# Two 4-byte float pieces instead of three bf16 ones, and four of eight tiles fetched by matmuls, in a graph network on one Trainium2 core

## The chip, the core and the metric

The kernel runs on one core of a Trainium2 chip (trn2). The core has TensorE (PE in the profile; PEld is its weight load), VectorE (DVE), ScalarE (ACT), GpSimd (POOL) and SyncE (SP), which run side by side and wait for each other by semaphores. DMAs are issued from the SP, ACT and POOL queues. The metric is device time of one execution in microseconds (us).

## The reference

Two parts, on 3125 nodes with 64 features and 100,000 edges with 16 features each. The first is a message layer; `ssp` is softplus minus log 2:

```python
g   = einsum('pr,fr->pf', f_ij, W_att)          # filter of an edge: 16 -> 64
x_j = ssp(ssp(x) @ W_j.T + b_j)
msg = x_j[idx_j] * g                            # a row of x_j per edge, times its filter
m   = x_i + segment_sum(msg, idx_i)             # summed at the other end of the edge
# three residual blocks on m, then x = layernorm(x + ...)
```

The second is two attention layers over the same edges, each of which is computed here as dense attention over 3125 x 3125 scores, biased by the logarithm of how many edges join two nodes; then another layer norm.

## The kernel before, in words

The 100,000 edges are laid out as 784 columns of 128 edges. Eight columns ("tiles") are one group, so there are 98 groups. For each group:

- **POOL** gathers rows of `x_j` from memory, 128 rows of 64 per indirect DMA (line 477), into `nodes_and_gaps` (`gx`, two buffers). It also adds the edges of a group four groups back (`BEHIND = 4`) to a table of edge counts in memory, 128 single elements per accumulating indirect DMA (line 486). A round is four tiles: four scatters, then the gathers of these four tiles. Before a round the queue waits until all scatters of the round before have landed (`count_added`). The first four groups have no scatters, and POOL's fifth group waits until all 50 clearing DMAs of the count table have landed (`counts_cleared`). The last four groups' scatters (32) follow the loop.
- Two of the eight tiles, `FETCHED = (3, 7)`, are not gathered. Their rows are fetched by PE: VectorE makes a one-hot of the target numbers (`match_target`, line 912; the numbers come by a broadcast DMA that ACT issues, line 343), PE multiplies it with a table of all `x_j` rows (`fetch_rows`, line 1292) into PSUM, and VectorE takes the right fifth of each row in five steps (`take_fifth`, lines 931 and 934).
- PE turns the edge features (line 1278), ACT copies them (line 610), and PE multiplies them with `W_att` in float32 (`filters`, line 1283).
- VectorE multiplies rows and filters (`messages`, line 952). A float32 message is split into three bf16 pieces whose sum is the message: ACT rounds (line 624), VectorE subtracts (962), ACT rounds (626), VectorE subtracts (967).
- The sum by source node is a matmul. A source number is split into a fifth (0 to 4) and a place in it (0 to 624). VectorE makes a one-hot of the place (`match_low`, line 940, 632 columns) and spreads the pieces over the five fifths, each time scaled by 1 or 0 (line 974, four fifths; ACT does the last, line 633). PE multiplies (`sum_tile`, line 1303): five blocks of places by three pieces, 15 matmuls of 320 columns per tile.
- VectorE counts equal edges (`match`, line 889, once per tile for the next group), with small copies around it (871 to 905, 946, 947).

The order on each engine is written out by hand; DVE's is `compute`, PE's is the last `edge_group`, ACT's is the first one. Semaphores only hold an engine back where data or buffers need it. After the 98 groups come the dense layers and the attention (lines from 1042 on), which the change touches only in where their score slots lie.

Of the kernel before, what the change touches and what calls it, by code (L numbers as in the profile page):

```python
# [7 lines left out]
F = 64  # L8
# [50 lines left out]
FETCHED = (G // 2 - 1, G - 1)  # L59
# [5 lines left out]
PIECES = 3  # L65
VHI = HI - 1
# [10 lines left out]
def build(nc, x, src, dst, edge_attr, W_att, W_i, b_i, W_j, b_j, W_v, b_v, rd_W, rd_b, rr_W, rr_b, gate,  # L77
          wq1, bq1, wk1, bk1, wv1, bv1, ws1, bs1, wq2, bq2, wk2, bk2, wv2, bv2, ws2, bs2, out):
    f32 = mybir.dt.float32
    f16 = mybir.dt.float16  # L80
# [16 lines left out]
    with ctx:  # L97
# [13 lines left out]
        T = sb("scores", SLOTS * HEADS * D)  # L111
# [33 lines left out]
        XJ = T[:, 1200:1200 + HC]  # L145
        XJn = grid(T, NT + 1, 3000, F, P)
# [3 lines left out]
        at = [5000]  # L150
# [14 lines left out]
        fT = taken(EP)  # L165
        Wblk = taken(G * F)
        low = hTt[:, HC:HC + (2 * ROUND - 1) * EP]
        low_pairs = taken((2 * ROUND - 1) * EP // 2)
        lowh = PS[:, 5, :].bitcast(bf16)[:, 0:(2 * ROUND - 1) * EP]
        ranked = taken16(2 * ROUND * EP, bf16).rearrange("p (s c) -> p s c", s=2)  # L170
        target_oh = taken16(NF * 5 * EP, bf16).rearrange("p (c e) -> p c e", c=NF * 5)[0:P]
        target_rows = [t[0:P, 0:NF * 5 * EP // 2].bitcast(f16) for t in (Rt, MBt)]
        target_cut = taken16(NF * 5 * EP, f16).rearrange("p (f c e) -> p f c e", f=NF, c=5)[0:NG]
        target_hi = Vt[:, HC:HC + NF * NG]
        target_lo = Vt[:, HC + NF * NG:HC + 2 * NF * NG]
        hi_matches = Vt[:, HC + 2 * NF * NG:HC + (2 + HI) * NF * NG]
        key_rows = [taken(G * EP) for _ in range(2)]
# [5 lines left out]
        iota_i = taken(LOW).bitcast(i32)  # L183
        iota_h = taken16(LOW, f16)
        msg, left = (Ht[:, u * G * F:(u + 1) * G * F] for u in range(2))
        pieces = taken16(PIECES * G * F, bf16).rearrange("p (i c) -> p i c", i=PIECES)
        onehot = taken16(G * LOW, bf16).rearrange("p (s c) -> p s c", s=G)
        spread = taken16(G * PIECES * HI * F, bf16).rearrange("p (s i h f) -> p s i h f", s=G, i=PIECES, h=HI)
        last_fifth = spread[:, :, :, HI - 1, :]
        src_i = taken(EJ).bitcast(i32)  # L190
        dst_o = take(EJ)
        dst_i = T[:, dst_o:dst_o + EJ].bitcast(i32)
        hi_all, lo_all, key_all, trash_all = (taken(EJ) for _ in range(4))
        at[0] = max(at[0], 11600)
        cnt_all = taken(EJ)
        cidx_all = taken(EJ).bitcast(i32)
        assert at[0] <= SLOTS * HEADS * D, at[0]
# [3 lines left out]
        def col(n):  # L201
# [4 lines left out]
        moved, weight, los, keyc = (col(G) for _ in range(4))  # L206
        hi_is = col(HI * G).rearrange("p (k s) -> p k s", k=HI)
# [6 lines left out]
        hi_now = col(NF * HI)  # L214
        lane_i = col(1).bitcast(i32)
        lane = col(1)
        rest = XJ[0:P, 0:NT * F].rearrange("p (h c f) -> p c h f", h=HI, c=5)
        rows_f32 = XJn[:, 0:NT, :].rearrange("p (h c) f -> p c h f", c=5)
        third = PIECES * HI * F // 2
        table = [t[0:P, HC + third * j:HC + third * j + third].bitcast(bf16).rearrange("p (i h f) -> p i h f", i=PIECES, h=HI)  # L220
                 for t, n in ((qTt, 3), (kTt, 2)) for j in range(n)]
        rows_out = PS[:, 7, EP:EP + HI * F]
        keys_at = [PS[0:KB, 5 + j // 4, (j % 4) * EP:(j % 4 + 1) * EP] for j in range(EJ // KB)]
        targets_at = [PS[0:NG, 7, (f + 1) * EP:(f + 2) * EP] for f in range(NF)]
        both_targets = PS[0:NG, 7, EP:(NF + 1) * EP].rearrange("p (f e) -> p f e", f=NF)
# [4 lines left out]
        Ts = T[0:P, :].rearrange("p (s h d) -> p s h d", s=SLOTS, h=HEADS)  # L230
# [13 lines left out]
        lnsum, lnvar = T[0:P, 9000:9000 + NT], T[0:P, 9100:9100 + NT]  # L244
        lnsq = grid(T, NT, 10000, F, P)
        osum, ovar = T[0:MW, 9000:9000 + ON], T[0:MW, 9100:9100 + ON]
        osq = grid(T, ON, 10000, F, MW)
# [93 lines left out]
        def load_targets(eng, g, u):  # L341

            eng.dma_start(target_rows[u].rearrange("p (o c) -> p o c", o=1),
                          target_dram[bass.ds(g, 1), :].unsqueeze(0).to_broadcast([P, 1, NF * 5 * EP])).then_inc(sem(f"targets_loaded{u}"), 16)
# [106 lines left out]
        def _(pool):  # L451
# [77 lines left out]
            for g in range(2 * CH):  # L529
                pool.wait_ge(sem("max_spread"), g + 1)  # L530
                for i in range(NT):
# [7 lines left out]
                    if not by_vector(g, i):  # L539
                        t = Ts[:, (g * NT + i) % SLOTS]  # L540
                        nc.gpsimd.tensor_tensor(t, t, MB, ALU.subtract).then_inc(sem("shifted"), 1)  # L541
# [14 lines left out]
        def _(act):  # L556
# [50 lines left out]
            def copy_fT(g):  # L607
                act.wait_ge(sem("fT_in_psum"), g + 1)
                act.wait_ge(sem("g_in_psum"), g)
                nc.scalar.activation(fT, PS[:, 7, 0:EP], ACT.Copy).then_inc(sem("fT_copied"), 1)  # L610

            copy_fT(0)
            for c in range(5):
                nc.scalar.activation(table[c][:, 0], rows_f32[:, c], ACT.Copy).then_inc(sem("table_first"), 1)
            act.wait_ge(sem("table_rest"), 5)
            for c in range(5):
                nc.scalar.activation(table[c][:, 1], rest[:, c], ACT.Copy).then_inc(sem("table_second"), 1)
# [3 lines left out]
            def edge_group(g, last):  # L621

                act.wait_ge(sem("messages"), g + 1)
                nc.scalar.activation(pieces[:, 0, :], msg, ACT.Copy).then_inc(sem("piece1"), 1)  # L624
                act.wait_ge(sem("left1"), g + 1)
                nc.scalar.activation(pieces[:, 1, :], left, ACT.Copy).then_inc(sem("piece2"), 1)
                act.wait_ge(sem("piece3"), g + 1)
                for s in range(G):
                    if s == 2 and not last:
# [925 lines left out]
```

## Time and profile before

| | |
|---|---|
| time, median of 3 runs | 3558.01 us (3557.75 to 3563.06) |
| span of the profiled execution, first to last instruction | 3562.4 us |
| busy: PE / DVE / POOL / ACT | 89% / 81% / 75% / 28% |
| granted TensorE clock, mean share of full speed | 0.958 |
| the edge groups with scatters, on POOL's queue | 155 to 2324 us |

The profiled execution is one execution; its span is 4.4 us above the median of the runs, and a time of its own around that span is not listed. Busy shares are means over stages with different limits, so the argument goes by stages. In the trace, a row of the timeline has a start, a length, the engine, the line, the operation with output and inputs, a count, and in brackets the idle time before it and what ended it. Instructions of an engine overlap a little, so what one costs in a row of many is the distance of the starts, not its length.

### The profile page before, as it was taken

To read this page: it belongs to the slowest core of one execution; us is meant where nothing else is said; L and a number is where in the kernel's file an instruction comes from. 1 tells how busy PE (TensorE), PEld (TensorE's weight loads), DVE (VectorE), ACT (ScalarE), POOL (GpSimd) and SP (SyncE) were. 2 spreads that over 40 slices of the span, in tenths; PEclk is the share of its full clock that TensorE was granted. 3 is DMA by queue.
4 is the path that set the end of the run, shared out by engine and by line. 5 is a ranking of instruction groups with operands and counts; after the bars stand their busy time and mean duration, and the time that the engine had idled before them with its cause. 6 is when DMAs were issued, how large, how long until landed. Compare 5 with 4: busy or idle time off the path is not lost.

```text
span 3562.4 us, 64347 instructions
## 1 busy us (share of the span) xinstructions
PE 3187.2 (89%) x20040; PEld 1823.5 (51%) x20040; DVE 2896.8 (81%) x8886; ACT 999.1 (28%) x1689; POOL 2663.7 (75%) x1764
## 2 busy tenths in 40 slices
PE   4899999999999999999999999976788888899996
PEld 3566666666666666666666666642222222322222
DVE  6688888888888888888888888868677775877886
ACT  3111111111111111111111111133455554233433
POOL 2288888888888888888888888861787888476874
PEclk7999999999999999999999999987899999999998
DMA  8633333333333333333333333315545452232320
GB/s 311 247 49 50 45 44 50 50 50 49 50 44 45 49 50 50 49 50 46 44 49 50 50 49 50 39 2 151 151 127 150 129 151 75 78 89 76 89 64 9
DMA packets 265753, 271.38 MB, mean 76 GB/s; under 512 B 145252, under 2 KB 224717, under 8 KB 265673
## 3 DMA queue, kind: packets, MB, share of 16 engines
q1 hardware_dynamic: 90905, 163.09, 15.3%
q0 software_dynamic: 131712, 19.76, 12.7%
q10 hardware_dynamic: 43056, 87.49, 8.0%
q8 instruction: 47, 0.77, 0.1%
q14 instruction: 33, 0.27, 0.0%
HBM read 189.11 MB, written 81.07 MB: 76 GB/s over the span
## 4 chain that ended last, share of the span: by engine, by line
POOL 47%; PE 19%; issue 17%; DVE 6%; DMA 5%; ACT 3%; SPq 3%; POOLq 1%; DVEq 0%
POOL edge_counts L486 27%; POOL nodes_and_gaps L477 14%; PE PS L1404 6%; PE PS L1427 6%; DMA edge_counts<-small 4%; POOL scores L541 4%; PE PS L1436 3%; SPq L366 2%; POOL counts_and_logs L524 1%; DVE scores L1142 1%; DVE PS L1153 1%; DVE counts_and_logs L1128 1%; PE PS L1416 1%; DMA edge_counts<-counts_and_logs 1%; ACT scores L729 1%
## 5 line engine op out<-in xcount | busy, mean ns | idle before, releaser
L1303 PE MATMUL PS<-scores 128*128 128x320 bf16 x11760 | 1707.2, 303 | 132.5 <-DVE scores L974 69.1
L1303 PEld LDWEIGHTS PS<-scores 128*128 128x128 bf16 x11760 | 1156.9, 99 | 664.4 <-DVE scores L974 160.5
L486 POOL DMA_INDIRECT edge_counts<-small x752 | 1211.6, 1611 | 282.0 <-issue 282.0
L541 POOL TENSOR_TENSOR scores<-scores,max_of_targets 125x896 f32<-125x896 f32 x335 | 701.5, 2140 | 191.4 <-ACT max_of_targets L724 142.0
L477 POOL DMA_INDIRECT nodes_and_gaps<-xj_rows,small x588 | 580.9, 988 | 242.4 <-issue 162.8
L974 DVE TENSOR_SCALAR scores<-scores,small 128x192 bf16<-128x192 bf16 x3136 | 748.2, 304 | 3.5
L889 DVE SCALAR_TENSOR_TENSOR scores<-scores,small,PS 128x512 bf16<-128x512 f32 x784 | 573.0, 731 | 0.0
L1142 DVE TENSOR_TENSOR scores<-PS,counts_and_logs 125x896 f32<-125x896 f32 x350 | 377.8, 1082 | 204.0 <-PE PS L1404 76.9
L624 ACT ACTIVATE scores<-nodes_and_gaps 128x512 bf16<-128x512 f32 x98 | 61.7, 630 | 1403.6 <-DVE nodes_and_gaps L952 929.8
L729 ACT ACTIVATE scores<-scores 125x896 f32<-125x896 f32 x350 | 329.9, 948 | 372.8 <-POOL scores L541 365.9
L1404 PE MATMUL PS<-q_features,k_features 64*125 64x448 f32 x1400 | 371.1, 612 | 68.0 <-DVE scores L1142 65.1
L1427 PE MATMUL PS<-scores,v_nodes 125*64 125x448 f32 x1400 | 348.5, 582 | 42.2 <-ACT scores L729 37.9
L1153 DVE TENSOR_TENSOR PS<-PS,scores 125x896 f32<-125x896 f32 x322 | 350.8, 1089 | 0.0
L633 ACT ACTIVATE scores<-scores,small 128x192 bf16<-128x192 bf16 x784 | 290.7, 443 | 90.0 <-DVE scores L967 73.8
L940 DVE TENSOR_SCALAR scores<-scores,small 128x632 bf16<-128x632 f16 x784 | 300.9, 404 | 0.0
L1292 PE MATMUL PS<-q_features,scores 125*128 125x320 bf16 x1764 | 278.4, 301 | 17.0 <-issue 11.1
L1404 PEld LDWEIGHTS PS<-q_features,k_features 64*125 64x125 f32 x1400 | 111.5, 191 | 324.2 <-DVE scores L1142 200.3
L934 DVE SCALAR_TENSOR_TENSOR nodes_and_gaps<-PS,small,nodes_and_gaps 128x64 f32<-128x64 f32 x784 | 212.7, 271 | 8.1
L1292 PEld LDWEIGHTS PS<-q_features,scores 125*128 125x128 bf16 x1764 | 171.3, 98 | 92.8 <-issue 18.6
L1427 PEld LDWEIGHTS PS<-scores,v_nodes 125*64 125x64 f32 x1400 | 71.9, 137 | 270.3 <-issue 135.9
L931 DVE TENSOR_SCALAR nodes_and_gaps<-PS,small 128x64 f32<-128x64 f32 x196 | 54.0, 275 | 183.6 <-PE PS L1292 95.9
L1292 PE MATMUL PS<-k_features,scores 125*128 125x320 bf16 x1176 | 195.3, 301 | 0.0
(192 smaller groups left out, 2124.0 us busy)
## 6 DMA issues: line engine op xcount, KB each, us to landing
counts_and_logs<-edge_counts SPq DMA_DIRECT2D x70, 980.0 KB
scores<-tile_keys ACTq DMA_DIRECT2D x96, 512.0 KB
edge_counts<-counts_and_logs SPq DMA_DIRECT2D x50, 766.0 KB
edge_counts<-counts_and_logs SPq DMA_DIRECT2D x35, 980.0 KB
running_max<-fetch_targets ACTq DMA_DIRECT2D x48, 312.5 KB
max_of_targets<-fetch_targets ACTq DMA_DIRECT2D x48, 312.5 KB
edge_counts<-small POOLq DMA_INDIRECT x752
nodes_and_gaps<-xj_rows,small POOLq DMA_INDIRECT x588
```

What stands on the lines that cost most here:

```text
L477: pool.indirect_dma_start(gx[u][:, s * F:(s + 1) * F], None, xj_dram, bass.IndirectOffsetOnAxis(ap=dcur[u][:, s:s + 1], axis=0)).then_inc( ...
L486: pool.indirect_dma_start(cnt_dram, bass.IndirectOffsetOnAxis(ap=index[:, s:s + 1], axis=0), value[:, s:s + 1], None, compute_op=ALU.add). ...
L541: nc.gpsimd.tensor_tensor(t, t, MB, ALU.subtract).then_inc(sem("shifted"), 1)
L729: nc.scalar.activation(t, t, ACT.Exp).then_inc(sem("weighed"), 1)
L889: nc.vector.scalar_tensor_tensor(ranked[:, s % 2, :], key_rows[u][:, r * ROUND * EP:(r + 1) * ROUND * EP], keyc[:, s:s + 1], lowh[:, EP * ...
L974: nc.vector.tensor_scalar(spread[:, s, :, h, :], pieces[:, :, s * F:(s + 1) * F], hi_is[:, h, s:s + 1], None, ALU.mult).then_inc(sem("tile ...
L1142: nc.vector.tensor_tensor(Ts[:, n % SLOTS], score_slot[slot_of(g, i)], C5[k % CBUFS][:, i % QN].unsqueeze(1).to_broadcast([P, HEADS, D]), ...
L1153: nc.vector.tensor_tensor(RM if i == NT - 1 else RP, RP, Ts[:, n % SLOTS], ALU.max).then_inc(sem("max_run"), 1)
L1292: ins = nc.tensor.matmul(rows_out, target_oh[:, 5 * f + c, :], table[c][:, i].rearrange("p h f -> p (h f)"), start=c == 0 and i == 0, stop ...
L1303: ins = nc.tensor.matmul(PS[:, b, 0:HI * F], onehot[:, s, b * P:b * P + 128], spread[:, s, i].rearrange("p h f -> p (h f)"), start=first a ...
L1404: ins = nc.tensor.matmul(score_slot[slot_of(g, i)][:, h, :], kT[q, i * P:(i + 1) * P], qT[q, c * D:(c + 1) * D], start=True, stop=True)
L1427: nc.tensor.matmul(AO[F * h:F * h + F, :], V[:, i, h, :], Ts[:, n % SLOTS, h, :], start=i == 0, stop=i == NT - 1, skip_group_check=True)
```

## The change

- `PIECES = 2`. The message is split into two float32r values (4 bytes): ACT writes the first, rounded by the write (`high_piece`), VectorE the second by one subtraction (`low_piece`). The table of `x_j` rows is split alike. One-hots, spread pieces and table are float32r, so each of these matmuls has 4-byte operands. A sum takes 10 matmuls per tile, a fetch 10 per fetched tile.
- `FETCHED = (2, 3, 6, 7)`: four tiles are fetched by PE, four gathered by POOL.
- All five fifths are spread by ACT (`BY_SCALAR`), none by VectorE: 40 ACT instructions of 128 x (2 x 64) per group.
- On VectorE the takes stand between other work; `stage_los`, `stage_fifths`, `keep_counts`, `move_earlier` are moved to the end of the group before, and the final step of the counts' index (`index_counts`) behind the next group's message.
- The features are turned in PSUM bank 6 (the filter's), before tile 1; the filter stands before tile 5; fetches before tiles 0, 2, 4 and 5. Targets come by two broadcast DMAs a group, issued with the keys' before ACT's tile 1; features' before tile 3.
- The one-hots, table and pieces get tensors of their own that share memory with the late score slots.

```diff
-FETCHED = (G // 2 - 1, G - 1)
+FETCHED = (2, 3, 6, 7)
+FETCHED_AT = (0, 2, 4, 5)
+TURNED_AT = 1
+FILTERED_AT = 5
+FEATURES_AT = 3
+EDGES_AT = 1
-PIECES = 3
-VHI = HI - 1
+PIECES = 2
+BY_VECTOR = ()
+BY_SCALAR = (0, 1, 2, 3, 4)
...
+            TOt = below("target_onehots", 2 * 5 * EP)
+            TBt = below("row_table", 5 * PIECES * HI * F)
+            EOt = below("source_onehots", G * LOW)
+            ESt = below("spread_pieces", G * PIECES * HI * F)
...
-            def edge_group(g, last):
+            def edge_group(g, u, late=False, last=False, edges=True):
                 act.wait_ge(sem("messages"), g + 1)
-                nc.scalar.activation(pieces[:, 0, :], msg, ACT.Copy).then_inc(sem("piece1"), 1)
-                act.wait_ge(sem("left1"), g + 1)
-                nc.scalar.activation(pieces[:, 1, :], left, ACT.Copy).then_inc(sem("piece2"), 1)
-                act.wait_ge(sem("piece3"), g + 1)
+                if not isinstance(g, int) or g:
+                    act.wait_ge(sem("spread_by_scalar"), len(BY_SCALAR) * G * g)
+                nc.scalar.activation(pieces[:, 0, :].bitcast(f32r), msg, ACT.Copy).then_inc(sem("high_piece"), 1)
+                act.wait_ge(sem("low_piece"), g + 1)
                 for s in range(G):
+                    if s == EDGES_AT and edges:
+                        act.wait_ge(sem("target_matched"), NF * (g + 1))
+                        load_targets(act, g + 2, u)
+                        act.wait_ge(sem("matched"), G * (g + 1))
+                        load_keys(act, g + 2, u)
+                    if s == FEATURES_AT and not last:
                         copy_fT(g + 1)
+                        if not late:
+                            load_features(act, g + 3, 1 - u)
                     if not isinstance(g, int) or g:
                         act.wait_ge(sem("tile_summed"), G * (g - 1) + s + 1)
-                    nc.scalar.activation(last_fifth[:, s], pieces[:, :, s * F:(s + 1) * F], ACT.Copy, scale=hi_is[:, VHI, s:s + 1]
-                                         ).then_inc(sem("last_fifth_spread"), 1)
+                    for h in BY_SCALAR:
+                        nc.scalar.activation(spread_pieces[:, s, :, h, :], pieces[:, :, s * F:(s + 1) * F], ACT.Copy, scale=hi_is[u][:, h, s:s + 1]
+                                             ).then_inc(sem("spread_by_scalar"), 1)
...
+                for f, s in enumerate(FETCHED):
+                    nc.vector.tensor_copy(lo[:, :, f], dstf_all[:, s:EJ:G]).then_inc(sem("vector_chain"), 1)
...
             def compute(g, u, k, first, counts, last, end):
...
+                match_low(g, 0, u, first)
                 dve.wait_ge(sem("messages"), g + 1)
+                dve.wait_ge(sem("high_piece"), g + 1)
+                nc.vector.tensor_tensor(pieces[:, 1, :].bitcast(f32r), msg, pieces[:, 0, :], ALU.subtract).then_inc(sem("low_piece"), 1)
+                match_low(g, 1, u, first)
...
+                match_and_spread(1)
+                fifth(0, 0)
+                match_target(g + 1, 1, 1 - u, k + u)
+                fifth(0, 1)
+                match_low(g, 3, u, first)
+                fifth(0, 2)
+                fifth(0, 3)
+                fifth(0, 4)
...
+                match_and_spread(7)
+                fifth(3, 0)
+                stage_los(g + 1, 1 - u)
+                fifth(3, 1)
+                stage_fifths(g + 1, 1 - u)
+                fifth(3, 2)
+                keep_counts(g + 1)
+                fifth(3, 3)
+                move_earlier(g + 1)
+                fifth(3, 4)
...
             def fetch_rows(g, f):
                 pe.wait_ge(sem("target_matched"), NF * g + f + 1)
-                pe.wait_ge(sem("fT_copied"), g + 1)
                 pe.wait_ge(sem("rows_taken"), HI * (NF * g + f))
...
             def edge_group(g, u, k, first, last):
                 for s in range(G):
+                    if s == TURNED_AT and not last:
+                        turn_features(g + 1, 1 - u, k + u)
+                    if s == FILTERED_AT and not last:
+                        filters(g + 1)
+                    for f in range(NF):
+                        if FETCHED_AT[f] == s and not last:
+                            fetch_rows(g + 1, f)
                     sum_tile(g, s, first)
```

How the instructions then stand. First POOL, in its loop over the groups with scatters; `edge_counts` is the count table, `nodes_and_gaps` holds the gathered rows. One group before:

```order
L486 DMA edge_counts<-small 9804800x1 x4
L477 DMA nodes_and_gaps<-xj_rows,small 128x64 x3
L484 REGISTER_ALU
L486 DMA edge_counts<-small 9804800x1 x4
L477 DMA nodes_and_gaps<-xj_rows,small 128x64 x3
L491 REGISTER_ALU
L493 ISA
```

The same group of the changed kernel:

```order
L513 DMA edge_counts<-small 9804800x1 x4
L504 DMA nodes_and_gaps<-xj_rows,small 128x64 x2
L511 REGISTER_ALU
L513 DMA edge_counts<-small 9804800x1 x4
L504 DMA nodes_and_gaps<-xj_rows,small 128x64 x2
L518 REGISTER_ALU
L520 ISA
```

The scatters are the same eight; between the rounds stand two gathers instead of three.

Then ACT, one of its first groups; `scores` and `spread_pieces` are the pieces, `tile_keys`, `fetch_targets` and `in_edge_attr` what the DMAs bring. Before:

```order
L624 ACTIVATE scores<-nodes_and_gaps 128x512
L626 ACTIVATE scores<-nodes_and_gaps 128x512
L633 ACTIVATE scores<-scores,small 128x3x64 x2
L610 ACTIVATE scores<-PS 128x128
L633 ACTIVATE scores<-scores,small 128x3x64 x6
L337 DMA scores<-tile_keys 128x1024
L343 DMA max_of_targets<-fetch_targets 125x1280
L333 DMA scores<-in_edge_attr_dram 32x128
L333 DMA scores<-in_edge_attr_dram 96x128
```

And of the changed kernel:

```order
L650 ACTIVATE scores<-nodes_and_gaps 128x512
L665 ACTIVATE spread_pieces<-scores,h_features 128x2x64 x5
L370 DMA v_nodes<-fetch_targets 125x1280
L370 DMA scores<-fetch_targets 125x1280
L361 DMA nodes_and_gaps<-tile_keys 128x1024
L665 ACTIVATE spread_pieces<-scores,h_features 128x2x64 x10
L637 ACTIVATE counts_and_logs<-PS 128x128
L357 DMA scores<-in_edge_attr_dram 32x128
L357 DMA scores<-in_edge_attr_dram 96x128
L665 ACTIVATE spread_pieces<-scores,h_features 128x2x64 x25
```

Eight spreads become 40, one of the two wide copies goes, and the DMAs, which stood behind the last spread, are issued between spreads; there are five instead of four.

## Rows read from the trace of the kernel before

**Rows 1.** The page, the chain that ended last, shares of the span by engine.

```profile
POOL 47%; PE 19%; issue 17%; DVE 6%; DMA 5%; ACT 3%; SPq 3%; POOLq 1%; DVEq 0%
```

**Rows 2.** Groups by line, 600 to 2300 us: count | busy us, mean ns | idle before.

```profile
L486 POOL DMA_INDIRECT edge_counts<-small x589 | 949.6, 1612 | 179.6 <-issue 179.6
...
L477 POOL DMA_INDIRECT nodes_and_gaps<-xj_rows,small x443 | 437.1, 987 | 135.1 <-issue 124.7 <-DMA edge_counts<-small 10.4
...
L952 DVE TENSOR_TENSOR nodes_and_gaps<-nodes_and_gaps,PS 128x512 f32<-128x512 f32 x73 | 50.3, 689 | 26.0 <-remote 23.8
```

**Rows 3.** Timeline, POOL: first scatter, last gather, one of the closing scatters.

```profile
155.01 1.63 POOL L486 DMA_INDIRECT edge_counts<-small  x1 [53.09 <-issue]
...
2323.10 0.95 POOL L477 DMA_INDIRECT nodes_and_gaps<-xj_rows,small  x1 [0.30 <-issue]
...
2336.14 1.55 POOL L486 DMA_INDIRECT edge_counts<-scores  x1 [2.24 <-DMA edge_counts<-scores]
```

**Rows 4.** Timeline, DVE, before POOL's scatters begin: the messages of two groups.

```profile
114.97 0.68 DVE L952 TENSOR_TENSOR nodes_and_gaps<-nodes_and_gaps,PS 128x512 f32<-128x512 f32 x1
...
136.38 0.68 DVE L952 TENSOR_TENSOR nodes_and_gaps<-nodes_and_gaps,PS 128x512 f32<-128x512 f32 x1
```

**Rows 5.** Chain of waits, 1628 to 1670 us: a round's last scatter until it landed.

```profile
1637.48 3.14 DMA edge_counts<-small
```

**Rows 6.** Timeline, POOL: the next round's first scatter.

```profile
1643.24 1.63 POOL L486 DMA_INDIRECT edge_counts<-small  x1 [0.30 <-issue]
```

**Rows 7.** Timeline, PE: bf16 sums, the float32 filter, then dense float32 matmuls.

```profile
1515.74 1.02 PE L1283 MATMUL PS<-scores 128*128 128x512 f32 x2
1516.60 6.28 PE L1303 MATMUL PS<-scores 128*128 128x320 bf16 x45
...
2364.06 2.90 PE L1346 MATMUL PS<-k_features,dense_weights 128*128 128x325 f32 x10
...
2429.35 6.14 PE L1374 MATMUL PS<-layer_weights,h_features 64*125 64x128 f32 x50
```

**Rows 8.** Timeline, DVE: conversions at the start, then a stretch of one group.

```profile
7.23 0.49 DVE L827 CAST scores<-scores 128x632 f16<-128x632 int32 x1
...
24.36 0.98 DVE L837 SCALAR_TENSOR_TENSOR scores<-scores 128x784 f32<-128x784 f32 x1
...
1509.57 0.59 DVE L934 SCALAR_TENSOR_TENSOR nodes_and_gaps<-PS,small,nodes_and_gaps 128x64 f32<-128x64 f32 x2
...
1511.80 0.73 DVE L889 SCALAR_TENSOR_TENSOR scores<-scores,small,PS 128x512 bf16<-128x512 f32 x1
...
1512.45 0.38 DVE L940 TENSOR_SCALAR scores<-scores,small 128x632 bf16<-128x632 f16 x1
1512.75 0.84 DVE L974 TENSOR_SCALAR scores<-scores,small 128x192 bf16<-128x192 bf16 x4
1513.51 0.73 DVE L889 SCALAR_TENSOR_TENSOR scores<-scores,small,PS 128x512 bf16<-128x512 f32 x1
```

**Rows 9.** Timeline, ACT and its queue: a wide copy, two feature DMAs, eight spreads.

```profile
12.75 1.56 ACT L573 ACTIVATE v_nodes<-counts_and_logs 128x1625 f32<-128x1625 f32 x1
...
1505.88 1.49 ACTq L333 DMA_DIRECT2D scores<-in_edge_attr_dram  x2
...
2330.22 2.87 ACT L633 ACTIVATE scores<-scores,small 128x192 bf16<-128x192 bf16 x8 [0.83 <-DVE scores L967]
```

**Rows 10.** Timeline, DVE and ACT: the last group, its sums' end, the first logarithms.

```profile
2326.57 0.69 DVE L952 TENSOR_TENSOR nodes_and_gaps<-nodes_and_gaps,PS 128x512 f32<-128x512 f32 x1 [0.85 <-DMA nodes_and_gaps<-xj_rows,small]
...
2347.75 0.11 DVE L1042 MEMSET counts_and_logs<- 125x64 f32 x1 [10.23 <-PE PS L1303]
...
2430.08 4.02 ACT L700 ACTIVATE counts_and_logs<-counts_and_logs 125x2240 f32<-125x2240 f32 x2
```

**Rows 11.** Timeline, DVE, the `ssp` at 31 us; the page, GB/s in 40 slices.

```profile
31.42 1.85 DVE L808 SCALAR_TENSOR_TENSOR scores<-q_features,v_nodes 128x1625 f32<-128x1625 f32 x1 [0.21 <-ACT v_nodes L577]
...
GB/s 311 247 49 50 45 44 50 50 50 49 50 44 45 49 50 50 49 50 46 44 49 50 50 49 50 39 2 151 151 127 150 129 151 75 78 89 76 89 64 9
```

More of the change, by code:

```diff
@@ L64 @@
 LOW = LO + 7
-PIECES = 3
-VHI = HI - 1
+PIECES = 2
+BY_VECTOR = ()
+BY_SCALAR = (0, 1, 2, 3, 4)
+EARLY_SLOTS = 11
 BEHIND = 4
@@ L79, in build @@
     f32 = mybir.dt.float32
+    f32r = mybir.dt.float32r
     f16 = mybir.dt.float16
@@ L204, in col @@
             return small[:, sc[0] - n:sc[0]]
-        moved, weight, los, keyc = (col(G) for _ in range(4))
-        hi_is = col(HI * G).rearrange("p (k s) -> p k s", k=HI)
+        moved, weight, keyc = (col(G) for _ in range(3))
+        staged = hTt[:, HC + (2 * ROUND - 1) * EP:HC + (2 * ROUND - 1) * EP + 2 * (HI + 1) * G]
+        los = [staged[:, u * G:(u + 1) * G] for u in range(2)]
+        hi_is = [staged[:, (2 + u * HI) * G:(2 + u * HI + HI) * G].rearrange("p (k s) -> p k s", k=HI) for u in range(2)]
         hi_k = col(HI * G).rearrange("p (k s) -> p k s", k=HI)
@@ L609, in copy_fT @@
                 act.wait_ge(sem("g_in_psum"), g)
-                nc.scalar.activation(fT, PS[:, 7, 0:EP], ACT.Copy).then_inc(sem("fT_copied"), 1)
+                nc.scalar.activation(fT, PS[:, 6, 0:EP], ACT.Copy).then_inc(sem("fT_copied"), 1)
             copy_fT(0)
             for c in range(5):
[L614 to L617, printed above, removed]
+                nc.scalar.activation(table[:, c, 0], rows_f32[:, c], ACT.Copy).then_inc(sem("table_high"), 1)
@@ L653, in _ @@
             for u in range(4):
[L654 to L658 removed]
+                edge_group(NG - 4 + u, u % 2, late=u > 0, last=u == 3, edges=u < 2)
             for k in range(4):
@@ L956, in compute @@
                     stage_counts(g + 2 - BEHIND, u, counts)
+                index_counts(g)
+                if not end:
+                    stage_keys(g + 1)
                 dve.wait_ge(sem("rows_staged"), 2 * g + 2)
-                for s in range(2):
-                    match_low(g, s, first)
+                match_low(g, 0, u, first)
                 dve.wait_ge(sem("messages"), g + 1)
-                dve.wait_ge(sem("piece1"), g + 1)
-                nc.vector.tensor_tensor(left, msg, pieces[:, 0, :], ALU.subtract).then_inc(sem("left1"), 1)
@@ L987, in compute @@
-                if not end:
-                    index_counts(g + 1)
+                dve.wait_ge(sem("high_piece"), g + 1)
+                nc.vector.tensor_tensor(pieces[:, 1, :].bitcast(f32r), msg, pieces[:, 0, :], ALU.subtract).then_inc(sem("low_piece"), 1)
+                match_low(g, 1, u, first)
+                if end:
+                    dve.wait_ge(sem("low_piece"), g + 1)
+                    for s in range(G):
+                        spread(g, s, u, first)
+                        if s > 1:
+                            match_low(g, s, u, first)
+                    return
@@ new lines, in compute @@
+                match_target(g + 1, 2, 1 - u, k + u)
+                match_and_spread(3)
+                fifth(1, 0)
+                match_low(g, 4, u, first)
+                fifth(1, 1)
+                match_low(g, 5, u, first)
+                fifth(1, 2)
+                fifth(1, 3)
+                fifth(1, 4)
+                match_and_spread(4)
+                match_target(g + 1, 3, 1 - u, k + u)
+                match_and_spread(5)
+                fifth(2, 0)
+                match_low(g, 6, u, first)
@@ new lines, in compute @@
+                fifth(2, 1)
+                match_low(g, 7, u, first)
+                fifth(2, 2)
+                fifth(2, 3)
+                fifth(2, 4)
+                match_and_spread(6)
+                if not last:
+                    match_target(g + 2, 0, u, k + 1)
+                match_and_spread(7)
[5 more added lines that the diff above has]
+                keep_counts(g + 1)
@@ L1013, in _ @@
             dve.wait_ge(sem("bd_ready"), 2)
+            for f in range(2):
+                match_target(0, f, 0, 0)
             dve.wait_ge(sem("keys_out"), 2)
@@ L1019, in _ @@
                 match(0, s, 0)
-            index_counts(0)
+            stage_los(0, 0)
+            stage_fifths(0, 0)
+            keep_counts(0)
+            move_earlier(0)
             ssp(Z, M)
```

256 lines of the change are left out of this document (118 added, 138 removed).

## The prediction

> **What bounds the kernel now.** I read the chain that ended last first: by engine it is POOL that carries it, with 47% of the span and another 17% of "issue" between POOL's instructions [rows 1]. PE is busier over the whole span, but a mean over stages says nothing about which wait ends last. The groups by line give the reason. Between 600 and 2300 us a scatter takes 1.612 us and the idle time before it is 179.6 / 589 = 0.305; a gather takes 0.987 and 135.1 / 443 = 0.305 [rows 2]. One group is eight scatters and six gathers: 8 x 1.917 + 6 x 1.292 = 15.34 + 7.75 = 23.09 us. The timeline confirms it over the whole stage: from the first scatter at 155.01 to the end of the last gather at 2324.05 lie 94 groups, (2169.04 + 0.3) / 94 = 23.08 us each [rows 3]. So POOL never waits for anybody in this stage. It is a narrow bound, though. Before the scatters begin, VectorE's messages of two groups are 136.38 - 114.97 = 21.4 us apart [rows 4]; that is the pace of PE, VectorE and ACT among themselves. Taking work from POOL alone would gain at most 1.7 us a group; what counts is whether the rest falls below POOL's new time too.
>
> **POOL.** Two gathers less: 23.08 - 2 x 1.292 = 20.50 us a group, over 94 groups 94 x 2.584 = 242.9 us. What hides under the gathers is the landing of a round's last scatter, since the next round waits for it. It landed 3.14 us after its start [rows 5], and the next round began at 1643.24 - 1637.48 = 5.76 us [rows 6]. With two gathers it begins after 4.47, which is 1.33 us more than the landing needs. I take nothing for this wait; the upper bound stands with the rivals.
>
> **PE.** In place of 120 + 30 bf16 matmuls of 320 columns per group there are 80 for the sums and 40 for the fetches, all float32r. No row shows that type. The bounds are the nearest rows: bf16 at 6.28 / 45 = 0.140 us at most, and float32 at 2.90 / 10 = 0.290 for 325 columns, where a float32 product is two such instructions [rows 7]. I take 0.140, for two reasons. A float32 product costs four times a bf16 one (2 x 0.290 against 0.140), as a product of two halves by two halves would, and one rounded value is one half. And its 4-byte weights don't show: float32 instructions of 128 columns, each with a load of its own, follow at 6.14 / 50 = 0.123 us [rows 7], below 0.140. So 120 x 0.140 = 16.8, with filter and turning (1.02 + 0.3) 18.1 us at most.
>
> The Trainium skill speaks against this (TensorE: Matmul & The Clock Gate, The mechanism): a weight load overlaps running matmuls only where the row group differs, and here all use all rows; its estimate for a load, columns / 1.2 GHz, is 107 ns (LDWEIGHTS). By it a matmul would cost 0.25. The trace disagrees for bf16, whose loads vanish in 0.140, and for the 0.123 us stream; no row of before shows it for float32r.
>
> **VectorE.** Gone are 32 spreads, at (1513.51 - 1512.75) / 4 = 0.19 us each 6.1, and one wide subtraction. Per group there remain or come:
> - 8 matches, by the starts 1511.80 and 1512.45 at 0.65: 5.2 us [rows 8];
> - 12 one-hots (8 sources, 4 targets). A 16-bit one costs 0.30 (1512.45 to 1512.75). With 4-byte output the nearest row is the conversion of 632 columns between 4 and 2 bytes, 0.49 long; less the 0.08 by which the 0.38 us row overlaps its follower, 0.41. The other end is one column a cycle: 784 columns took 0.98, so 632 take 0.82, or 0.74 with the overlap. I take 0.41, the row with the same width: 4.9 us [rows 8];
> - 20 takes. Two back to back last 0.59, so a pair costs 0.32 and one with work between 0.19; six pairs in the new order: 6 x 0.32 + 14 x 0.19 = 4.6 [rows 8];
> - message and low piece, 0.69 each [rows 2]: 1.4; a dozen small instructions, at most 0.17 each: 2.0.
>
> Sum 18.1 us. The takes wait for PE's fetches. Followed through one group by these numbers, in us from the message: tile 0 is spread by 3.8, tiles 0 and 1 are summed by 6.9, fetch 1 ends at 8.3, and VectorE asks for it at 8.2; fetch 2 ends at 12.5, asked for at 12.1. With the semaphores' own time that is some 0.7 of waiting: 18.8 us.
>
> **ACT.** Eight spreads of 192 columns take 2.87, 0.36 each; a column costs at most 1.56 / 1625 = 0.00096 [rows 9], so 128 columns cost 0.36 - 64 x 0.00096 = 0.30. 40 x 0.30 = 12.0, about 1 for the other copies, and five DMA issues at 1.49 / 2 [rows 9], 3.7 at most: 16.7 us. That is more than three times the work of before and still under POOL's time; were it on the path, 12 us a group would show.
>
> So all three fall below 20.5, by 1.7 us at the least, and POOL stays the bound. The moved small copies lie on VectorE under POOL's cover and count nothing; VectorE's wait for the gathers grows instead. `index_counts` now runs behind the message, and the closing scatters wait for it: some 2 us, in POOL's tail beside the dense layers.
>
> **The two ends.** The last group has no POOL in it. Before, it ran from 2326.57 to 2347.75, 21.2 us [rows 10]. Now: message, high and low piece some 2.2, 40 spreads at 0.30, the last tile's ten matmuls 1.4: 15.6. Gain 5.6, if the logarithms at 2430.08 (they follow ACT's copies at once) find their counts in time; POOL's tail comes 2 us later and they want them 5.6 earlier, so 0 to 5.6. In the beginning the doubled `split_targets` and `target_cut` and four copies come ahead of the `ssp` at 31.42, which had only 0.21 us of slack [rows 11]. That is 5 x 196 + 5 x 256 + 4 x 98 = 2652 more columns, at 0.98 / 784 = 0.00125 us each [rows 8] 3.3, less the slack 3.1 us, all on the way to the clearing DMAs on which POOL's first scatter waits. In that phase, the first two slices, the DMAs move 311 and 247 GB/s [rows 11] and have no room: twice the target bytes, in the two first loads and the four groups that ACT loads for, is 6 x 0.31 = 1.9 MB more, about 6 us. Together +9, bounds 0 and 12.
>
> **Sum.** 3562.4 - 242.9 - 5.6 + 9 = 3322.9 us for this execution's span. The median of the runs is 4.4 below the span: **3318 us**.
>
> **Rivals.**
> - *VectorE or the take-fetch loop becomes the bound.* For it: 18.8 is close to 20.5, and rows_out is one buffer, so each fetch waits for the last take and each take for the fetch. At 21.5 a group, 1.58 x 94 = 148 gained: 3413. With one-hots at 0.74 VectorE needs 18.8 + 12 x 0.33 = 22.8: only 26 gained, 3535. Against: the conversion row.
> - *The scatter's landing takes the gathers' place.* Target and key broadcasts are now issued together, 1.1 MB. If one landing a group falls into them and takes twice its 3.14, the round waits 6.28 - 4.47 = 1.8 us: 94 x 1.8 = 170 of the gain, 3488. It decides above 4.47. Against: POOL shows no such wait now, with 0.8 MB bursts and 5.76.
> - *Slower: a float32r matmul at float32's pace.* At 0.290 a group is 120 x 0.290 + 1.3 = 36.1 us on PE, 13 more than now: 98 x 13 = 1274, 4830 us. Above (20.5 - 1.3) / 120 = 0.160 PE is the bound; above 0.182 the change loses. Serial weight loads have the same sign and a smaller size.
> - *VectorE holds POOL up less, or more.* A closing scatter, with VectorE mostly idle, takes 1.55 against 1.612 [rows 2, 3]: 8 x 0.06 = 0.5 us a group, 47 us to gain, 3271; as much to lose if it doubles, 3365.
>
> The Trainium skill has a rule for the last (SBUF — State Buffer, Who interferes with whom): a two-port VectorE instruction shuts GpSimd out of a shared port, and so from writing DMA descriptors. Here such instructions fall from 42 to 12 a group but get longer; the trace agrees as far as the 0.06 us go.
>
> **Chances.** POOL stays the bound, 3295 to 3345: 66%. VectorE or the loop: 16%, two thirds of it below 3425. Landings: 6%. Float32r slow: 7%. POOL faster than 3290: 3%; the rest nothing or unforeseen. For 8 in 10: 3290 to 3425. Faster by over 0.2% (7 us, what a measurement of this kernel can tell from no change): 0.91; within: 0.02; slower: 0.07.
>
> **What would show it.** POOL's scatters and gathers with 0.30 idle before each, a group 20.5 us long from about 164 us on; float32r rows 0.14 apart; one-hots of some 0.49 length; ACT's spreads 0.30 apart; VectorE's message waiting for gathers, not for PE. I am wrong if POOL's idle time grows: before a scatter that follows gathers it is the landing; before a round's beginning, with `targets_staged` late, it is VectorE; if PE has no idle time, it is float32r.

## The result and the profile after

The changed kernel takes 3698.08 us (median of 4 runs, 3696.72 to 3702.28) against 3558.03 for the kernel before beside it: a ratio of 1.0391, 95% interval 1.0376 to 1.0405. It is slower by 140 us; 3318 was predicted. The profiled execution spans 3700.5 us, 138.1 more than before's 3562.4.

The page, the shares of the chain that ended last and the scatters' group, which answer [rows 1]:

```profile
POOL 29%; DMA 27%; PE 18%; issue 13%; DVE 6%; SPq 3%; ACT 3%; POOLq 1%; DVEq 0%
...
L513 POOL DMA_INDIRECT edge_counts<-small x752 | 1204.5, 1602 | 645.7 <-DMA edge_counts<-small 394.1
```

DMA stood at 5% before and now carries 27%, and it is POOL's own scatters that POOL waits for. The groups by line, 600 to 2300 us, answer [rows 2]:

```profile
L513 POOL DMA_INDIRECT edge_counts<-small x555 | 890.2, 1604 | 443.1 <-DMA edge_counts<-small 295.0 <-issue 148.1
...
L504 POOL DMA_INDIRECT nodes_and_gaps<-xj_rows,small x278 | 282.1, 1015 | 84.7 <-issue 63.4 <-DMA edge_counts<-small 21.3
...
L1000 DVE TENSOR_TENSOR nodes_and_gaps<-nodes_and_gaps,PS 128x512 f32<-128x512 f32 x70 | 48.1, 687 | 267.4 <-DMA nodes_and_gaps<-xj_rows,small 267.4
```

Scatters last what they did (1.604 us), gathers too (1.015), and there are two gathers fewer. But 555 scatters are 69.4 groups, and 295.0 / 69.4 = 4.25 us of idle time a group end with a scatter's landing. VectorE waits for the gathers, so it isn't the bound. POOL's timeline shows where the wait stands; it answers [rows 3, 5, 6]:

```profile
166.48 1.63 POOL L513 DMA_INDIRECT edge_counts<-small  x1 [50.78 <-issue]
...
1518.70 1.55 POOL L513 DMA_INDIRECT edge_counts<-small  x1 [0.30 <-issue]
1520.56 1.04 POOL L504 DMA_INDIRECT nodes_and_gaps<-xj_rows,small  x1 [0.30 <-issue]
1521.90 0.98 POOL L504 DMA_INDIRECT nodes_and_gaps<-xj_rows,small  x1 [0.30 <-issue]
1527.02 1.83 POOL L513 DMA_INDIRECT edge_counts<-small  x1 [4.15 <-DMA edge_counts<-small]
...
2461.18 0.98 POOL L504 DMA_INDIRECT nodes_and_gaps<-xj_rows,small  x1 [0.30 <-issue]
```

The chain of waits gives the two landings of this group, of the second round's last scatter and then of the first's:

```profile
1508.53 2.98 DMA edge_counts<-small
...
1518.70 7.52 DMA edge_counts<-small
...
1526.26 0.76 issue
```

One takes 3 us, as before, the other 7.5, and two gathers cover 4.47. From the long landing's end at 1526.22 to the next scatter at 1527.02 another 0.80 us pass, nearly all of it the "issue" above, so this round starts 7.52 + 0.80 - 4.47 = 3.85 us later than without a wait. In the same stretch ACT issues its loads, right behind VectorE's message. The timeline of VectorE (the message), then of ACT's queue:

```profile
1514.28 0.69 DVE L1000 TENSOR_TENSOR nodes_and_gaps<-nodes_and_gaps,PS 128x512 f32<-128x512 f32 x1 [4.37 <-DMA nodes_and_gaps<-xj_rows,small]
...
1517.38 0.28 ACTq L370 DMA_DIRECT2D running_max<-fetch_targets  x1
...
1517.82 0.28 ACTq L370 DMA_DIRECT2D max_of_targets<-fetch_targets  x1
...
1518.33 0.36 ACTq L361 DMA_DIRECT2D counts_and_logs<-tile_keys  x1
```

The loads are issued 3.1 us after the message and the scatter starts 4.4 us after it. In the kernel before a group's message stood at 1496.69, a round's last scatters at 1498.97 and 1510.46, and ACT issued keys and targets at 1504.42 and 1505.01, about 8 us after the message and between the two landings. This is its timeline of VectorE, POOL and ACT's queue:

```profile
1496.69 0.69 DVE L952 TENSOR_TENSOR nodes_and_gaps<-nodes_and_gaps,PS 128x512 f32<-128x512 f32 x1 [1.42 <-remote]
...
1498.97 1.64 POOL L486 DMA_INDIRECT edge_counts<-small  x1 [0.31 <-issue]
...
1504.42 0.36 ACTq L337 DMA_DIRECT2D scores<-tile_keys  x1
...
1505.01 0.28 ACTq L343 DMA_DIRECT2D max_of_targets<-fetch_targets  x1
...
1510.46 1.57 POOL L486 DMA_INDIRECT edge_counts<-small  x1 [0.31 <-issue]
```

The account of the 138.1 us, from the two timelines: the first scatter comes 166.48 - 155.01 = 11.5 later; from it to the end of the last gather lie 2295.7 us against 2169.0, 126.6 more; from there to the first logarithms 3.7 less; the attention layers 3.7 more (1136.0 against 1132.3; the other runs here lie between 1129.4 and 1136.2, and I can't say why). A group takes 24.4 us: the 20.50 of the prediction and 4.25 - 0.30 = 3.95 of waiting.

### The profile page after: what moved, and what is told of

It is laid out like the page before. It is cut to its first block, busy times and chain, and to the rows that moved or that the text cites. A ratio compares the mean times of both kernels' runs of the same rounds, so it can differ in the third digit from the quotient of the medians.

```text
span 3700.5 us, 60329 instructions
## 1 busy us (share of the span) xinstructions
PE 3071.2 (83%) x17102; PEld 2260.2 (61%) x17102; DVE 2706.3 (73%) x6822; ACT 1827.6 (49%) x4722; POOL 2474.3 (67%) x1568
## 4 chain that ended last, share of the span: by engine, by line
POOL 29%; DMA 27%; PE 18%; issue 13%; DVE 6%; SPq 3%; ACT 3%; POOLq 1%; DVEq 0%
DMA edge_counts<-small 26%; POOL edge_counts L513 21%; PE PS L1491 6%; PE PS L1514 5%; PE PS L1523 3%; POOL nodes_and_gaps L504 3%; SPq L393 2%; POOL scores L568 2%; POOL late_scores L568 2%; POOL counts_and_logs L551 1%; DVE PS L1240 1%; DVE counts_and_logs L1215 1%; PE PS L1503 1%; DMA edge_counts<-counts_and_logs 1%; DVE late_scores L1229 1%
## 5 line engine op out<-in xcount | busy, mean ns | idle before, releaser
L1391 PE MATMUL PS<-spread_pieces,source_onehots 128*128 128x320 f32 x7840 | 1393.1, 337 | 355.9 <-ACT spread_pieces L665 219.2
L1391 PEld LDWEIGHTS PS<-spread_pieces,source_onehots 128*128 128x128 f32 x7840 | 1311.1, 210 | 387.5 <-ACT spread_pieces L665 374.3
L665 ACT ACTIVATE spread_pieces<-scores,h_features 128x128 fp32r<-128x128 f32 x3920 | 1179.2, 389 | 180.5 <-DVE scores L1012 107.3
L1379 PE MATMUL PS<-row_table,target_onehots 125*128 125x320 f32 x3920 | 658.5, 315 | 41.2 <-DVE nodes_and_gaps L970 20.3
L1379 PEld LDWEIGHTS PS<-row_table,target_onehots 125*128 125x128 f32 x3920 | 596.9, 191 | 124.0 <-DVE nodes_and_gaps L970 88.9
L568 POOL TENSOR_TENSOR late_scores<-late_scores,max_of_targets 125x896 f32<-125x896 f32 x199 | 418.3, 2141 | 103.2 <-ACT max_of_targets L741 79.3
L976 DVE TENSOR_SCALAR source_onehots<-scores,h_features 128x632 fp32r<-128x632 f16 x784 | 444.7, 568 | 3.2
L568 POOL TENSOR_TENSOR scores<-scores,max_of_targets 125x896 f32<-125x896 f32 x136 | 284.0, 2129 | 84.6 <-ACT max_of_targets L741 60.5
L908 DVE SCALAR_TENSOR_TENSOR counts_and_logs<-nodes_and_gaps,small,PS 128x512 bf16<-128x512 f32 x392 | 288.9, 737 | 0.0
L908 DVE SCALAR_TENSOR_TENSOR counts_and_logs<-counts_and_logs,small,PS 128x512 bf16<-128x512 f32 x392 | 288.8, 738 | 0.0
```

The lines of the kernel that those rows point to most:

```text
L665: nc.scalar.activation(spread_pieces[:, s, :, h, :], pieces[:, :, s * F:(s + 1) * F], ACT.Copy, scale=hi_is[u][:, h, s:s + 1]).then_inc(se ...
L908: nc.vector.scalar_tensor_tensor(ranked[:, s % 2, :], key_rows[u][:, r * ROUND * EP:(r + 1) * ROUND * EP], keyc[:, s:s + 1], lowh[:, EP * ...
L976: nc.vector.tensor_scalar(onehot[:, s, :], iota_h, los[u][:, s:s + 1], None, ALU.is_equal).then_inc(sem("low_matched"), 1)
L1379: ins = nc.tensor.matmul(rows_out, target_oh[:, f % 2, c * EP:(c + 1) * EP], table[:, c, i].rearrange("p h f -> p (h f)"), start=c == 0 an ...
L1391: ins = nc.tensor.matmul(PS[:, b, 0:HI * F], onehot[:, s, b * P:b * P + 128], spread_pieces[:, s, i].rearrange("p h f -> p (h f)"), start= ...
```

## The experiments

Theory L: the loads beside the scatter's landing make it long. Its rival C: PE, VectorE and ACT had become the bound, at a granted clock of 0.917 (before: 0.958), and POOL's wait only filled idle time.

**loads_tile3 and loads_tile4.** `EDGES_AT` is the tile of ACT's loop at which the loads stand.

```
-EDGES_AT = 1
+EDGES_AT = 3      (loads_tile4: 4)
```

> The changed kernel with the target and key loads issued at ACT's fourth tile (EDGES_AT = 3) instead of its second; nothing else. Theory L (the loads, issued 3.1 us after the message, fall on the landing of the first round's last scatter, started 4.4 us after the message): issued about 7 us after the message they begin when that scatter, alone, has landed at 7.5 us. The wait of some 4.2 us a group before the second round goes; at most 1.5 us a group comes back before the next group's first round. Time 3330 to 3480 us. Theory C (PE, VectorE and ACT among themselves have become the bound, at a granted clock of 0.917, and POOL's wait only takes up what would be idle anyway): the wait moves to another place on POOL and the time stays above 3650 us.

> The same with EDGES_AT = 4: loads issued some 8.7 us after the message, ending near 18 us. Theory L: the first round's landing is free, but the end of the loads reaches the second round's last scatter, started about 14.6 us after the message, so a wait of 0 to 2.5 us comes before the next group's first round; VectorE asks for the new targets some 17.5 us after the message and may wait for them 0 to 1 us. Time 3330 to 3560 us, and not under that of the loads at the fourth tile by more than 0.5%. Theory C: above 3650 us.

At tile 4: 3354.24 us, ratio to before 0.9417 (0.9393 to 0.9441). At tile 3: 3724.99, 1.0458 (1.0429 to 1.0486). The first lies in theory L's range; the second is a miss, and with it the 0.5% by which the two were to differ at most. ACT's timeline of loads_tile3 (its message is at 1504.87) and the landing from its chain of waits say why:

```profile
1507.21 1.57 ACT L665 ACTIVATE spread_pieces<-scores,h_features 128x128 fp32r<-128x128 f32 x5 [0.91 <-DVE scores L1012]
1508.44 0.28 ACTq L370 DMA_DIRECT2D v_nodes<-fetch_targets  x1
...
1509.28 7.93 DMA edge_counts<-small
```

Fifteen spreads stand ahead of the load in the program, but it is issued when five have begun: 3.6 us after the message, hardly later than at tile 1. At tile 4 the loads stand behind the feature copy at tile 3, which waits for PE; with the message at 1515.47 they are issued at 1523.04, 7.6 us after it:

```profile
1522.52 0.25 ACT L637 ACTIVATE counts_and_logs<-PS 128x128 f32<-128x128 f32 x1
1523.04 0.28 ACTq L370 DMA_DIRECT2D running_max<-fetch_targets  x1
```

POOL waits for a landing there no longer; what it waited for from 700 to 2200 us (us in total, times, longest):

```profile
POOL edge_counts L513 <- issue: 174.3, 568, 0.6
...
POOL edge_counts L513 <- DMA edge_counts<-small: 2.3, 2, 1.3
```

Rival C falls: with the loads out of the way the mean granted clock is 0.957, so the lower clock followed from the wait and did not cause it.

**gated_tile3** tests that reading of ACT's queue, that not the place but a wait sets the time of issue.

```
 if s == EDGES_AT and edges:              (EDGES_AT = 3)
+    act.wait_ge(sem("tile_summed"), G * g + 1)
     act.wait_ge(sem("target_matched"), NF * (g + 1))
```

> The changed kernel with the loads at ACT's fourth tile, as in the run loads_tile3, and one wait more ahead of them: until PE has summed this group's first tile. Theory S (ACT's queue issues a transfer as soon as it comes to it, some ten spreads before those ahead of it in the program have run; what sets its time is the wait in front of it, and loads_tile3 had none that held it): the loads are now issued 6 to 7.5 us after the message in place of 3.6, the first round's landing takes 3.1 us again, 3330 to 3420 us. Rival (loads_tile4 was fast for another reason than the time of issue, such as the order of features and targets on the queue): above 3650 us, as loads_tile3.

3358.28 us, 0.944 (0.9415 to 0.9465), with the loads 6.0 us after the message (1505.30 against 1499.34). Theory S holds: here the targets are ahead of the features again, as in loads_tile3, so their order is not what made loads_tile4 fast.

**before_early** makes the fault in the kernel before, by moving nothing but the loads.

```
 for s in range(G):
+    if s == 1 and u is not None:
+        load_edges(g + 2, u)
...
-edge_group(2 * k + u, False)
-load_edges(2 * k + u + 2, u)
+edge_group(2 * k + u, False, u)
```

> The kernel before, with its key and target loads (0.83 MB) issued at ACT's second spread instead of behind the last; nothing else. They then start some 4.5 us after the message, and the landing of the first round's last scatter (started 2.9 us after the message, landed alone at 6.0) falls among them. Theory L: that landing takes 6 to 8 us instead of 3.1, against 5.76 us of cover by three gathers, so a wait of 0.3 to 2.2 us a group appears that the kernel before doesn't have: 3585 to 3765 us. Rival (three gathers cover it, or the loads do not lengthen a landing): 3550 to 3565 us, with no wait before a round.

3692.55 us, 1.0364 (1.0338 to 1.0391). The chain of waits and POOL's timeline show a landing of 6.51 us and a wait behind three gathers:

```profile
1504.33 6.51 DMA edge_counts<-small
...
1511.64 1.62 POOL L486 DMA_INDIRECT edge_counts<-small  x1 [1.86 <-DMA edge_counts<-small]
```

From 700 to 2200 us the wait is 109.2 us in 62 groups, 1.76; less 0.30, by 94 groups, 137 us, and 130 are measured. So the place of the loads alone costs 130 us, even behind three gathers. (The 140 us of the change are a net of this kind of loss and of two gathers gained.)

**few_targets** asks for the bytes.

```
+m = 2 * n if isinstance(g, int) and g < 2 else 32
-eng.dma_start(t[0:P, o:o + n]...  target_dram[..., f * n:(f + 2) * n]...
+eng.dma_start(t[0:P, o:o + m // 2]...  target_dram[..., f * n:f * n + m]...
```

> The changed kernel with the loads where it has them, but of the targets of groups 2 to 97 only 32 of 1280 columns are brought (the rest of the targets stays that of the first two groups, so part of the fetch is left out of the computation). The burst falls from 1.14 to 0.5 MB and the number of transfers stays. Theory L, with the bytes in flight as the cause: the last scatter's landing falls from 7.5 us to under 6, the wait before the second round from 4.2 to under 1.8 us, time 3350 to 3520 us. Rival Q (the cause is the number of transfers or their place, or the scatter is slow for another reason than the bytes): the landing stays above 7 us and the time above 3650 us.

3320.49 us, 0.9318 (0.9295 to 0.9342): better than expected. The round begins 1521.18 - 1516.40 = 4.78 us after the last scatter, with 0.50 of idle time instead of 0.30; less the 0.80 from a landing to the next start, the landing took 4.0 by estimate:

```profile
1516.40 1.55 POOL L514 DMA_INDIRECT edge_counts<-small  x1 [0.30 <-issue]
...
1521.18 1.63 POOL L514 DMA_INDIRECT edge_counts<-small  x1 [0.50 <-issue]
```

This run leaves out most of the targets, so it isn't the change without its fault. That it lies on the 3318 of the prediction is partly luck: POOL takes 20.55 us a group, as predicted, but its first scatter stands at 153.98, 10 us ahead of the predicted 164.

**targets_early** leaves the targets and moves the keys.

```
     load_targets(act, g + 2, u)          (still at tile 1)
-    act.wait_ge(sem("matched"), G * (g + 1))
-    load_keys(act, g + 2, u)
+if s == 4 and edges:
+    act.wait_ge(sem("matched"), G * (g + 1))
+    load_keys(act, g + 2, u)
```

> The changed kernel with the targets (0.64 MB) where it issues them, at the second tile, and the keys (0.51 MB) at the fifth, behind the feature copy. Three landings so far: 3.1 us with no loads beside it, 6.5 with 0.83 MB (before_early), 7.5 with 1.14 MB; the keys alone left it short enough that the next round began 4.8 us after the scatter. If the bytes in flight set it: about 5.2 us here, so the next round starts some 1.5 us late, 3400 to 3540 us. Rival K (the keys are the heavy part, the targets slow nothing): under 3380 us. Rival T (the targets alone do it, whatever else is in flight): landing above 7 us, above 3620 us.

3680.37 us, 1.0338 (1.0321 to 1.0355). My interpolation over bytes misses; rival T's numbers came. The targets, 0.64 MB, do all of the harm, and the keys, 0.51 MB, next to none. The landing from the chain of waits, then a stretch of the same group by windows (us, the busy time of the five engine columns, granted clock, share of the 16 DMA engines, GB/s):

```profile
1507.47 7.50 DMA edge_counts<-small
...
1509.00:1510.00 1.00, 1.00 (x6) 1.00 (x4) 0.95 (x4) 1.00 (x5) 0.69 (x2) 0.50 0.31 67
```

In this stretch the keys are not issued yet, and the targets are the only load under way. The busy share is 0.31, which is 5 of 16 engines. The targets go to 125 partitions, the keys to 128.

**gathers_front** puts all four gathers behind the first round.

```
 for e in range(G):
-    if s + e not in FETCHED: gather(g, u, s + e)
+    if s == 0 and e not in FETCHED: gather(g, u, e)
```

> The changed kernel with all four gathers behind a group's first round of scatters and none behind the second. The loads stay where they are. Theory L with the phase as its core (the message waits for the gathers, the loads follow the message by 3.1 us, so they always meet the last scatter of the round that follows the last gather): the loads now meet the landing of the second round, which has only the scatter's own 1.86 us of cover; that wait grows from 4.2 to some 6 to 7 us a group, while the first round's landing is free: 3780 to 3960 us. Rival N (only the cover counts and the loads fall anywhere): 7.1 us of cover for one round, 1.5 us of waiting for the other: 3450 to 3560 us.

3533.82 us, 0.9932 (0.9913 to 0.9951): my phase argument misses, and the time is rival N's. The timeline of POOL has a wait before each round, 2.22 and 1.10:

```profile
1511.92 1.56 POOL L513 DMA_INDIRECT edge_counts<-small  x1 [2.22 <-DMA edge_counts<-small]
...
1525.37 1.95 POOL L513 DMA_INDIRECT edge_counts<-small  x1 [1.10 <-DMA edge_counts<-small]
```

The loads don't fall anywhere, though, as rival N has it. The waits of VectorE, 700 to 2100 us, show what I had left out: its copy L896 behind the message waits 130.0 us, 60 times, for landed counts. With the gathers early that, and no longer the gathers, ties VectorE and the loads to POOL's rounds, and the long landing (7.05) is again that of the first round, which now has four gathers of cover.

**wide_targets, wide_tile4, before_early_wide.** Theory E: a landing waits for the DMA engine with the longest queue, and the targets fill five. The targets are written to 128 partitions, of which 125 are read; in wide_tile4 with `EDGES_AT = 4`, in the third in before_early.

```
-eng.dma_start(t[0:P, o:o + n]...    to_broadcast([P, 1, 2 * n])
+eng.dma_start(t[0:128, o:o + n]...  to_broadcast([128, 1, 2 * n])
```

> The changed kernel with the loads where it has them (second tile); the target broadcasts write 128 partitions instead of 125 (0.66 MB in place of 0.64), the last three of which nobody reads. In targets_early the share of busy DMA engines stands at 0.31 while the targets alone are loaded, 5 of 16, and 125 rows can be dealt evenly to 5 engines, not to 16. Theory E (a scatter's landing waits for the engine with the longest queue, and the targets fill 5 of them): spread over 16, the share in that stretch is near 1, the landing falls from 7.5 to some 4.0 to 5.5 us, the next round starts 0 to 1.8 us late, 3325 to 3490 us. Theory B (the bytes beside the scatter count, on whichever engines): landing about 7.5 us as before, 3680 to 3710 us.

> Both: targets to 128 partitions and the loads at the fifth tile, behind the feature copy. POOL has no wait left to lose against loads_tile4 (3354 us), so by theory E only what the loads do elsewhere can go, the start above all: 3325 to 3355 us, and the wait for targets at the start shorter. Theory B: 3350 to 3365 us.

> The run before_early (the kernel before with its loads at ACT's second spread) with the target broadcast to 128 partitions. Theory E: the landing falls from 6.5 us to some 4 to 5.2 us, which three gathers cover, the wait before a round goes, 3545 to 3590 us. Theory B: 3685 to 3700 us as before_early.

wide_targets: 3439.96 us, 0.9669 (0.9646 to 0.9692). Its landing (chain of waits), the windows and POOL's next round:

```profile
1516.79 4.58 DMA edge_counts<-small
...
1518.00:1519.00 1.00, 0.92 (x7) 0.75 (x6) 0.93 (x4) 1.00 (x5) 0.69 (x2) 1.00 1.10 374
...
1522.18 1.62 POOL L513 DMA_INDIRECT edge_counts<-small  x1 [1.10 <-DMA edge_counts<-small]
```

With more bytes the landing is 4.58 in place of 7.5 (from 700 to 2200 us 4.3 to 5.8, against 6.8 to 8.3 in the changed kernel). The 374 GB/s are targets and keys together; the share can pass 1 in this view, so 1.10 is read as all 16 engines busy. In the changed kernel's own windows the same loads, of which only the targets' bytes move as yet, show this:

```profile
1520.00:1521.00 1.00, 1.00 (x6) 1.00 (x5) 0.96 (x5) 1.00 (x5) 0.69 (x2) 0.50 0.32 69
```

A wait is left in wide_targets: 105.7 us in 68 groups from 700 to 2200 us, 1.55, less 0.30. So the place of the loads still counts.

before_early_wide: 3563.39 us, 1.0013 (1.0003 to 1.0022). Of the 130 us of before_early nearly all are gone; from the first scatter to the last gather it takes 2175.3 us against before's 2169.0 and before_early's 2292.5. The landings beside a load that its chain of waits shows are 4.25 to 5.96 long, more than the 4 to 5.2 expected, and three gathers just cover them. Theory B fails in both kernels. Of theory E the runs show that the targets take five engines, and that the same targets on 16 shorten the landing; that the scatter waits for the engine with the longest queue is argued from this and not seen.

The Trainium skill (DMA: Bandwidth & Descriptors, Why a DMA increments its semaphore by 16 and not by 1) has the rule: a copy issued from ACT's or SP's queue runs on the largest number of engines, 16 at most, that divides the slowest dimension of both its sides, so 125 rows run on 5. The trace agrees, with 0.31 and 0.32 of 16. That each engine takes turns between the queues it has work for (same page, Queues, rings and completion order) would be how the scatter is held up; no run here shows the turns themselves.

wide_tile4 is the fastest version that computes everything: 3333.18 us, 0.9366 (0.9351 to 0.938), 365 us under the changed kernel. Its first scatter and its scatters from 600 to 2000 us, with no idle time that a landing ends:

```profile
150.39 1.63 POOL L513 DMA_INDIRECT edge_counts<-small  x1 [41.42 <-issue]
...
L513 POOL DMA_INDIRECT edge_counts<-small x542 | 873.2, 1611 | 165.1 <-issue 165.1
```

## Why the prediction was wrong

**The step that failed** is "With two gathers it begins after 4.47, which is 1.33 us more than the landing needs. I take nothing for this wait". The 3.14 us of [rows 5] were measured where no load ran: ACT had issued one burst at 1619.21 and issued the next at 1641.30, after that scatter had landed at 1640.62. The change moves the loads onto that very landing, and it needs 7.5 us there. The wait is 3.95 us a group, 3.95 x 94 = 371 us, against the 243 gained.

**The rival that came true** (the landing takes the gathers' place) was mis-sized: the landing was taken to double, where it grew 2.4-fold, and the 0.80 us from a landing to the next scatter was left out, so the wait was put at 1.8 us for 3.95. The sign that the prediction named for it, idle time before a scatter that follows gathers, is the one that shows. It got 6%, because "POOL shows no such wait now, with 0.8 MB bursts and 5.76". That argument compared sizes without asking when the loads run. before_early has the same loads and the same cover and does wait. The timeline of before had the places, 8 us after the message and between two landings, and the range stopped below this rival's price.

**POOL**, 20.50 us a group: right once the loads are out of the way, 8 x 1.916 + 4 x 1.340 = 20.7 in wide_tile4 (gathers 1.035 instead of 0.987 long). Its rival of faster scatters did not come: 1.604 against 1.612, although VectorE's two-port instructions fell to 12 a group, so the runs bear nothing of it out.

**PE**, 0.140 us a matmul: 0.153 at the full clock (thirty in 4.58 us, loads_tile4), 9% more, far from the 0.25 of serial weight loads and the 0.29 of float32. Two rows of PE's timeline, one behind an idle time, one later in the same group:

```profile
1518.66 3.04 PE L1391 MATMUL PS<-spread_pieces,source_onehots 128*128 128x320 f32 x10 [4.61 <-ACT spread_pieces L665]
...
1525.77 3.14 PE L1391 MATMUL PS<-spread_pieces,source_onehots 128*128 128x320 f32 x20
```

The first ten take as long as twenty later on: behind 4.6 us of idle time the windows show a granted clock of 0.50, the 1.2 GHz level, until about 1524. In loads_tile4, with 1.60 us before them, they run at 1.00 and take 1.74.

**VectorE**, 18.8 us: in wide_tile4 the group of 20.7 less 106.9 / 68 = 1.57 of waiting for gathers, 19.1. One-hots are 0.54 long and 0.46 apart, for 0.41. (The other end, 0.82 for 632 columns, is 0.79 by proportion to the 784 columns in 0.98; the sum didn't use it.) **ACT**: spreads 0.30 apart, as worked out.

**The ends.** The last group takes 2481.85 - 2464.33 = 17.5 us for the predicted 15.6 ([rows 10] give 21.2 before). The start cost 11.5 for 9, and its cause was only partly what I wrote. The `ssp` at 31.42 comes at 33.41, 2.0 late for 3.1. The rest is not the number of bytes: wide_targets loads more of them, and its first scatter stands at 152.96, ahead of before's 155.01. The chain of waits reaches the first scatter through the clearing DMAs of the count table. The last one is issued at 136.18 and lands 29.0 us later; in wide_targets at 125.22, and 26.5 later. So the 125 rows slow the start too; how they hold the clearing up is not shown. VectorE also waits for targets, 17.9 us from 60 to 165 us and nothing in wide_targets, but that is not on this chain.

## What to carry over

Before a transfer is moved, look where in the loop it will run and what lands there: a landing read in a quiet stretch is no price for one beside a load, and a loop whose loads follow a message locks the two together in every pass. Give a broadcast a count of partitions that 16 divides (here 128 for 125), even if the last rows are never read. To place a DMA in time, put a wait in front of it; instructions ahead of it on the queue's engine did not hold it here.

## What was not expected of the hardware

- A load to 125 partitions from ACT's queue keeps 0.31 of the 16 DMA engines busy and moves 67 GB/s while it is the only load (targets_early). A small scatter from POOL's queue beside it lands in 7.5 us instead of 3.0; with 128 partitions in 4.6, though the keys are loaded beside it as well (wide_targets).
- Transfers on ACT's queue were issued while ten activations that stand ahead of them in the program had not begun (loads_tile3).
- The same ten float32r matmuls took 1.74 us behind 1.60 us of idle time, at a granted clock of 1.00, and 3.04 behind 4.61, at 0.50.
